# VectorE's steps in another order around the emptying of each bank, and two small moves at the start of a mixture-of-experts kernel

### What is the reference?

```python
def cond(hidden, ids, down_w, down_b, up_w, up_b, ln_g, ln_b):     # per sample: the weights of its profile
    z = relu(einsum('bsh,bhk->bsk', hidden, down_w[ids]) + down_b[ids][:, None])
    y = hidden + einsum('bsk,bkh->bsh', z, up_w[ids]) + up_b[ids][:, None]
    mu, var = mean(y, -1), var(y, -1)
    return (y - mu) * rsqrt(var + 1e-5) * ln_g[ids][:, None] + ln_b[ids][:, None]

def ffn(x, Wm, bm, expert_emb, W1, b1, W2, b2, Wo, bo):
    t = (x @ Wm + bm).reshape(-1, 32)                 # 8 heads of 32 per token
    w = softmax(t @ expert_emb, -1)                   # 16 experts
    topw, topi = top_k(w, 2)
    hmid = gelu(einsum('td,edi->tei', t, W1) + b1)    # every expert, 128 wide, exact gelu
    eo = einsum('tei,eio->teo', hmid, W2) + b2
    sel = take_along_axis(eo, topi[:, :, None], 1)
    return (sel * topw[:, :, None]).sum(1).reshape(x.shape) @ Wo + bo

x = x + ffn(cond(x, ids, ...), ...)                   # x: 16 samples x 256 tokens x 256, float32
```

### What was edited?

VectorE's choice steps are numbered and placed anew: steps 0 and 1 of a sample now follow its logits in group 7 of the pass before, and in groups 2 to 5 the step that empties single bank 1 (finish, scale_ynT, keep_heads) stands ahead of some of the choice steps that were before it. The arithmetic of the steps stays the same; what were steps 6, 7, 8 and 9 are now 8, 6, 9 and 7. Sample 1's logits go to single bank 0 instead of 1. The load of sample 0's second half of parts is issued directly after the first, ahead of the loads of sample 2.

```diff
--- before.py
+++ after.py
@@ -35,9 +35,8 @@
 AHEAD = {"down": 2, "up": 2, "turn": 2, "heads0": 2, "heads1": 2, "logits": 2, "project0": -1, "project1": -1}
 DRAINS = {"down": 1, "up": 1, "turn": 2, "heads0": 1, "heads1": 1, "route": 1, "logits": 1, "project0": 1, "project1": 1, "mix": 1, "experts": 1}
 LATE = {1: ("mix", -1, 1), 5: ("route", 1), 6: ("mix", 0, 0)}
-CHOSEN_IN = {0: (0, 6), 2: (7, 10), 3: (10, 12), 4: (12, 14), 5: (14, 19)}
 FIRST = ((1, "down", 0), (1, "up", 0), (0, "down", 1), (1, "turn", 0), (0, "up", 1), (1, "heads0", 0), (0, "heads1", 0),
-         (1, "logits", 0), (0, "turn", 1), (1, "heads0", 1), (0, "heads1", 1), (1, "logits", 1))
+         (1, "logits", 0), (0, "turn", 1), (1, "heads0", 1), (0, "heads1", 1), (0, "logits", 1))
 
 
 def at_least(eng, sem, value):
@@ -275,6 +274,7 @@
                 sp.dma_start(dst[:], src).then_inc(tail_consts, 16)
             store_first_parts()
             load_parts(0, 0)
+            load_parts(0, 1)
             load_xT(2)
             load_profile(2)
             load_x(2)
@@ -283,7 +283,8 @@
             load_first_wb()
 
             for p in range(SAMPLES):
-                load_parts(p, 1)
+                if p > 0:
+                    load_parts(p, 1)
                 load_wb(p, 1)
                 if p > 0:
                     store_out(p - 1)
@@ -414,7 +415,7 @@
                 nc.scalar.activation(w1_s[:], w1_raw, ACT.Identity).then_inc(w1_high, 1)
 
             def half_angle(s):
-                act.wait_ge(single_drained[1], drained[("logits", s)])
+                act.wait_ge(single_drained[where[("logits", s)]], drained[("logits", s)])
                 at_least(act, choose_step, CHOOSE * (s - 1))
                 nc.scalar.activation(th[s % 2][:], ldiff[s % LRING][:], ACT.Tanh, scale=0.125).then_inc(tanh_ready, 1)
 
@@ -485,12 +486,13 @@
                 nc.vector.tensor_scalar(hT[s % 2][:, o], single[b][:, 0:TOK], bm_s[:, o:o + 1], None, ALU.add).then_inc(single_drained[b], 1)
 
             def logit_differences(s):
-                dve.wait_ge(single_filled[1], filled[("logits", s)])
-                grouped = single[1][:, 0:T2 * HE].rearrange("p (g e) -> p g e", e=EXPERTS)
+                b = where[("logits", s)]
+                dve.wait_ge(single_filled[b], filled[("logits", s)])
+                grouped = single[b][:, 0:T2 * HE].rearrange("p (g e) -> p g e", e=EXPERTS)
                 nc.vector.tensor_reduce(lmax[:], grouped, AX_X, ALU.max).then_inc(lmax_ready, 1)
                 dve.wait_ge(lmax_ready, s + 1)
                 dst = ldiff[s % LRING][:].rearrange("p (g e) -> p g e", e=EXPERTS)
-                nc.vector.tensor_tensor(dst, grouped, wide(lmax), ALU.subtract).then_inc(single_drained[1], 1)
+                nc.vector.tensor_tensor(dst, grouped, wide(lmax), ALU.subtract).then_inc(single_drained[b], 1)
 
             def by_head(t):
                 return t[:].rearrange("p (g e) -> p g e", e=EXPERTS)
@@ -507,7 +509,7 @@
                 if n == 0:
                     if s == 0:
                         dve.wait_ge(tail_consts, 16 * 7)
-                    dve.wait_ge(single_drained[1], drained[("logits", s)])
+                    dve.wait_ge(single_drained[where[("logits", s)]], drained[("logits", s)])
                     last = v.scalar_tensor_tensor(out=t_s[:], in0=diff[:], scalar=0.0, in1=rank_s[:], op0=ALU.is_equal, op1=ALU.mult)
                 if n == 1:
                     after(0)
@@ -525,25 +527,25 @@
                     after(4)
                     last = v.tensor_tensor(by_head(t_q), by_head(t_rest), wide(t_m), ALU.is_equal)
                 if n == 6:
+                    after(5)
+                    last = v.tensor_tensor(t_s[:], t_q[:], rank_s[:], ALU.mult)
+                if n == 7:
+                    after(6)
+                    last = v.tensor_reduce(t_m[:], by_head(t_s), AX_X, ALU.max)
+                if n == 8:
                     dve.wait_ge(tanh_ready, s + 1)
                     last = v.tensor_scalar(e_den[:], th[s % 2][:], -1.0, 1.0, ALU.mult, ALU.add)
-                if n == 7:
-                    after(5)
-                    last = v.tensor_tensor(t_s[:], t_q[:], rank_s[:], ALU.mult)
-                if n == 8:
-                    after(6)
+                if n == 9:
+                    after(8)
                     last = v.reciprocal(e_den[:], e_den[:])
-                if n == 9:
+                if n == 10:
                     after(7)
-                    last = v.tensor_reduce(t_m[:], by_head(t_s), AX_X, ALU.max)
-                if n == 10:
-                    after(9)
                     last = v.tensor_tensor(by_head(t_two), by_head(t_s), wide(t_m), ALU.is_equal)
                 if n == 11:
                     after(10)
                     last = v.tensor_tensor(t_two[:], t_one[:], t_two[:], ALU.add)
                 if n == 12:
-                    after(8)
+                    after(9)
                     last = v.scalar_tensor_tensor(out=e_q[:], in0=th[s % 2][:], scalar=1.0, in1=e_den[:], op0=ALU.add, op1=ALU.mult)
                 if n == 13:
                     after(12)
@@ -569,6 +571,10 @@
                                            t_rz[:].rearrange("p (n a) -> p n a", a=HPT).unsqueeze(3).to_broadcast([P, T2 * CC, HPT, EXPERTS]), ALU.mult)
                 last.then_inc(choose_step, 1)
 
+            def choose(s, first, end):
+                for n in range(first, end):
+                    choose_two(s, n)
+
             def keep_route(s):
                 b = where[("route", s)]
                 dve.wait_ge(single_filled[b], filled[("route", s)])
@@ -629,43 +635,72 @@
             normalise(1)
             low_w1(1)
             logit_differences(0)
-            for n in range(CHOOSE):
-                choose_two(0, n)
+            choose(0, 0, CHOOSE)
             logit_differences(1)
+            choose(1, 0, 2)
             for p in range(SAMPLES + 1):
                 for g in range(BLOCKS):
                     k = BLOCKS * p + g
-                    if k == 1:
-                        keep_route(0)
-                    if g == 2 and real(p - 1) and p < SAMPLES:
-                        keep_mixed(p - 1, 1)
-                    if g == 7 and real(p):
-                        keep_mixed(p, 0)
-                    if g == 6 and real(p + 1):
-                        keep_route(p + 1)
-                    if g == 3 and real(p + 2):
-                        normalise(p + 2)
-                    if real(p + 1) and g in CHOSEN_IN:
-                        for n in range(*CHOSEN_IN[g]):
-                            choose_two(p + 1, n)
-                    if g == 1 and real(p + 2):
-                        residual(p + 2)
-                        statistics(p + 2)
-                    if g in (2, 3) and real(p - 1) and p < SAMPLES:
-                        finish(p - 1, g - 2)
-                    if g == 4 and real(p + 2):
-                        scale_ynT(p + 2)
-                    if g in (5, 6) and real(p + 2):
-                        keep_heads(p + 2, g - 5)
-                    if g == 7 and real(p + 2):
-                        logit_differences(p + 2)
+                    conditioned, chosen, mixed = real(p + 2), real(p + 1), real(p - 1) and p < SAMPLES
+                    if g == 0 and chosen:
+                        choose(p + 1, 2, 7)
+                    if g == 1:
+                        if k == 1:
+                            keep_route(0)
+                        if chosen:
+                            choose(p + 1, 7, 8)
+                        if conditioned:
+                            residual(p + 2)
+                            statistics(p + 2)
+                    if g == 2:
+                        if mixed:
+                            keep_mixed(p - 1, 1)
+                        if chosen:
+                            choose(p + 1, 9, 10)
+                        if mixed:
+                            finish(p - 1, 0)
+                        if chosen:
+                            choose(p + 1, 10, 11)
+                    if g == 3:
+                        if conditioned:
+                            normalise(p + 2)
+                        if mixed:
+                            finish(p - 1, 1)
+                        if chosen:
+                            choose(p + 1, 11, 12)
+                    if g == 4:
+                        if chosen:
+                            choose(p + 1, 12, 13)
+                        if conditioned:
+                            scale_ynT(p + 2)
+                        if chosen:
+                            choose(p + 1, 13, 14)
+                    if g == 5:
+                        if chosen:
+                            choose(p + 1, 14, 15)
+                        if conditioned:
+                            keep_heads(p + 2, 0)
+                        if chosen:
+                            choose(p + 1, 15, CHOOSE)
+                    if g == 6:
```

(26 more changed lines are left out.)

### What does the profiler show before the change?

How to read it: one execution, slowest core, us unless ns; L and a number is a source line. 1 busy time by engine, 2 the same in 40 slices (tenths; PEclk the granted TensorE clock), 3 DMA queues, 4 the chain that set the end, 5 groups by cost and what they waited for, 6 DMA issues and landing times.

```text
span 692.7 us, 10973 instructions
## 1 busy us (share of the span) xinstructions
PE 654.4 (94%) x3944; PEld 337.5 (49%) x3944; DVE 499.7 (72%) x845; ACT 554.8 (80%) x569; POOL 341.4 (49%) x324
## 2 busy tenths in 40 slices
PE   4687999999999999999999999999999999999997
PEld 3443545545454554545545455554544545544442
DVE  1968586877868687786868778686877868677333
ACT  1466888878888888888888888888888888888884
POOL 2215635546554554655445465544546554445452
PEclk9879999999999999999999999999999999999999
DMA  7559897859678684966969496696949768493920
GB/s 202 156 140 228 184 209 156 190 145 214 154 174 208 144 194 141 214 159 145 216 148 204 132 215 173 139 212 149 211 119 216 188 135 199 99 210 96 212 62 16
DMA packets 40055, 116.23 MB, mean 168 GB/s; under 512 B 5954, under 2 KB 26818, under 8 KB 35906
## 3 DMA queue, kind: packets, MB, share of 16 engines
q1 hardware_dynamic: 40002, 115.53, 70.2%
HBM read 100.83 MB, written 14.68 MB: 167 GB/s over the span
## 4 chain that ended last, share of the span: by engine, by line
PE 66%; DVE 22%; issue 5%; DMA 3%; SPq 2%; ACT 2%; DVEq 0%
PE psum L785 28%; PE psum L777 23%; DVE wout L594 5%; DVE yn L471 4%; PE psum L793 3%; PE psum L679 2%; PE psum L739 2%; PE psum L687 2%; DVE ynT L477 2%; ACT hid L425 2%; PE psum L709 2%; PE psum L722 2%; DMA wb<-route_scratch 2%; DVE e_q L550 2%; DVE t_q L562 1%
## 5 line engine op out<-in xcount | busy, mean ns | idle before, releaser
L425 ACT ACTIVATE hid<-psum,b_s 128x1024 f32<-128x1024 f32 x512 | 533.5, 1116 | 104.2 <-PE psum L777 102.6
L777 PE MATMUL psum<-parts,w_s 128*128 128x512 f32 x1024 | 315.1, 430 | 6.8 <-ACT hid L425 3.9
L785 PE MATMUL psum<-hid,w_s 128*32 128x512 f32 x2048 | 254.7, 600 | 6.8 <-DVE hT L485 4.1
L594 DVE SCALAR_TENSOR_TENSOR wout<-psum,b_s,wb 128x512 f32<-128x512 f32 x256 | 190.1, 749 | 93.9 <-PE psum L785 81.2
L777 PEld LDWEIGHTS psum<-parts,w_s 128*128 128x128 f32 x1024 | 180.8, 190 | 121.8 <-ACT hid L425 57.5
L354 POOL TENSOR_TENSOR total<-total,wout 128x512 f32<-128x512 f32 x126 | 167.5, 1351 | 90.5 <-DVE wout L594 90.5
L351 POOL TENSOR_TENSOR total<-wout 128x512 f32<-128x512 f32 x64 | 81.8, 1299 | 158.4 <-DVE wout L594 158.4
L785 PEld LDWEIGHTS psum<-hid,w_s 128*32 128x32 f32 x2048 | 49.1, 108 | 142.8 <-issue 43.7
L334 POOL TENSOR_TENSOR lo<-hT,hi 128x256 fp32r<-128x256 f32 x32 | 23.5, 755 | 28.9 <-ACT hi L397 28.5
L709 PE MATMUL psum<-ynT,wm_s 128*128 128x256 f32 x128 | 34.6, 398 | 1.6 <-DVE ldiff L493 1.6
L454 DVE TENSOR_TENSOR y<-psum,xb 128x512 f32<-128x512 f32 x16 | 11.1, 692 | 33.0 <-PE psum L687 33.0
(11 more groups left out here) (60 smaller groups left out, 422.4 us busy)
## 6 DMA issues: line engine op xcount, KB each, us to landing
wb<-route_scratch SPq DMA_DIRECT2D x124, 512.0 KB, 8.8
parts<-parts_scratch SPq DMA_DIRECT2D x64, 256.0 KB, 6.4
xT<-in_xt SPq DMA_DIRECT2D x16, 256.0 KB, 3.8
pf<-in_prof SPq DMA_DIRECT2D x16, 256.0 KB, 3.9
xin<-in_x SPq DMA_DIRECT2D x16, 256.0 KB, 4.0
parts_scratch<-hi SPq DMA_DIRECT2D x32, 128.0 KB
parts_scratch<-lo SPq DMA_DIRECT2D x32, 128.0 KB
out_rows<-fin SPq DMA_DIRECT2D x15, 256.0 KB, 3.7
```

Source lines behind the costliest of these rows:

```text
L425: nc.scalar.activation(hid[k % 2][:, j], hidden_banks(n), ACT.Gelu, bias=b1_s[:, e:e + 1]).then_inc(gelu_done, 1)
L594: nc.vector.scalar_tensor_tensor(out=wout[:, g, cols], in0=single[h], scalar=b2_s[:, g:g + 1], in1=wb[c][:, g, cols], op0=ALU.add, op1=ALU ...
L777: last = nc.tensor.matmul(hidden_banks(n)[:, cols], w1_s[:, e], parts[c][:, cols], start=True, stop=True)
L785: last = nc.tensor.matmul(single[h][HD * j:HD * (j + 1)], w2_s[:, GROUPS * j + k % GROUPS], hid[k % 2][:, j, h * HALF:(h + 1) * HALF], sta ...
```

### How long did it take before?

| what | value |
|---|---|
| time, median of 3 runs | 693.91 us (693.2 to 694.49) |
| the profiled execution: its own time, its span | 694.44 us, 692.7 us |
| TensorE (PE) busy | 654.4 us, 94% |
| VectorE (DVE) busy | 499.7 us, 72% |
| ScalarE (ACT) busy | 554.8 us, 80% |
| GpSimd (POOL) busy | 341.4 us, 49% |
| share of the chain that ended last | PE 66%, DVE 22%, issue 5%, DMA 3% |
| weighting of one half (L594) | 749 ns mean, x256 |
| granted TensorE clock, mean | 0.990 |

### What did the forecast say?

The prediction took TensorE to bound the kernel, with waits in groups 3, 4 and 5. From 693.9 us it took 2.5 us off at the start and added 1.4 us over 14 passes: 692.8 us, range 689.5 to 697.0.

### Faster or slower?

The kernel needs nearly the same time, 0.30% more.

The changed kernel takes 696.39 us (median of 15 runs, 694.59 to 699.04), the kernel before 693.91 us beside it (15 runs). The ratio is 1.0030, with a 95% interval from 1.0016 to 1.0044. The profiled executions stand the same way: spans of 694.8 and 692.7 us.

What follows compares the result with a forecast made beforehand.

Steps and rivals of the forecast that it cites:

- Groups 3 and 4 gain 0.3 us each by emptying the bank first: Experts' product, groups 3 and 4: TensorE's waits for the bank VectorE empties go, about 0.3 us each, 0.6 us a pass.
- Group 5 loses 0.5 to 0.8 us: Group 5, heads' product to route's transpose: 4.3 to 4.6 us instead of 3.79, so 0.5 to 0.8 us later.
- The wait for keep_heads that the prediction put at 0.5 us: Group 5 before the change: some 0.5 us of the 3.79 us from heads' product to transpose is this wait.
- The rest of the pass stays as it is: Middle pass outside groups 3, 4 and 5: no gain or loss was counted there.
- The start gives 2.5 us: Start of the kernel: loading both parts together and sample 1's logits on the other bank take 2.5 us off.
- The early load of parts: Start: loading both parts together takes away TensorE's 1.9 us wait for parts.
- The transpose's wait behind the weighting: Start: the 1.6 us wait shortens, as weights' rows for sample 0's second half are asked for over 1 us earlier.
- the logits on the other bank: Start, sample 1: the other bank frees TensorE earlier, but the first weighting waits for its load either way; no separate size.
- a loss of 0.1 us a pass: Passes between a gain of 0.1 and a loss of 0.2 us each; taken as 1.4 us lost over 14 passes.
- the time named for the other side: Whole kernel, about 695.7 us: steps 15 to 18 keep 2.37 us, start gives 1 us, 14 passes lose 0.2 us each.

### Why was the prediction wrong?

The main cause of the slower kernel: each middle pass became 0.29 us longer (40.68 to 40.97), because one new wait of TensorE for VectorE and one that grew outweigh the two that were taken away. The new one is in group 5, where the route's transpose now waits 1.03 us for the weighting of half 0, which stands behind steps 15 to 18. The one that grew, from 0.24 to 0.54 us, is in group 0, where the weighting ends later because the steps that now stand there run for longer beside GpSimd's work. With the order of group 5 put back alone the kernel took 692.3 us, with that of group 0 alone 692.3 us, with both 687.5 us, against 696.4 us changed and 693.9 us before. In a pass 0.33 and 0.27 us are gained in groups 3 and 4, 0.54 us are lost in group 5, 0.32 us in group 0 and 0.03 us in the others together.

- **Groups 3 and 4 gain 0.3 us each by emptying the bank first: right.** The stretches fell by 0.33 and 0.27 us. But the 0.27 us of group 4 is a gain only under the new order of group 5; under the old one TensorE's wait for keep_heads (which empties the bank in group 5) was 0.6 us instead of 0.3 and took it back.
- **Group 5 loses 0.5 to 0.8 us, since keep_heads, steps 15 to 18 and the weighting now all stand between the heads' product and the transpose: right.** It lost 0.54 us. (The wait for keep_heads that the prediction put at 0.5 us was 0.31 us; its sum did not use it.) The lower end of the range was the right one: step 18 took 0.61 us after 1.14 before, when GpSimd's additions to xin were over.
- **The rest of the pass stays as it is: the step that failed.** The prediction added up groups 3, 4 and 5 and left out group 0 without a reason, although the change moves two steps out of it into group 7 and one into it. It looks harmless by count, five steps for six. Those five took 4.27 us and the six 4.0 us: three of the five ran beside GpSimd's operations and took 1.09, 1.39 and 0.89 us, where of the six the disturbed ones took 0.88, 0.93 and 0.74 us. TensorE's next early product already followed half 1's weighting closely, so the delay was paid in full, 0.32 us a pass and some 4 us in all. Without it the measured terms make a gain of 0.06 us a pass, and the kernel with group 0's order put back alone took 692.3 us, faster than the kernel before. With GpSimd's addition to xb cut to 8 columns, and VectorE's order left as changed, this loss was gone and the kernel took 690.9 us; that shows that the company of this addition is enough to make the loss, not that the other stretched steps have no part.
- **The start gives 2.5 us: too large.** With both of its moves undone the kernel took 697.9 us, so they give 1.5 us. The early load of parts took away the wait of 1.9 us. The transpose's wait behind the weighting, which was to shrink as well, fell only from 1.64 to 1.45 us. The first weighting, however, came later, at 48.49 us after 47.50, and the logits on the other bank let TensorE start sample 2's down no earlier (36.96 us after 36.56). The two kernels' profiles already stood 0.7 us apart at 20 us, ahead of both moves, and TensorE's granted clock was not the same in them. From 20 to 40 us, where TensorE waited often and was busy 12.1 us before and 11.8 us after, it changed between its levels of 1.2 and 2.4 GHz, and the mean was 0.72 of full speed before and 0.83 after; from 40 to 60 us it was 0.93 and 1.00. So these profiles alone do not give the size of the gain; the 1.5 us rest on the kernel's time and on its first pass, 41.69 us against 43.13 us with the moves undone.

The sum with the measured terms: the route's transpose of sample 1 came at 66.73 us after 68.38, a gain of 1.65 us; from there to the end 0.34 us in group 0 of the first pass, 0.29 us in each of 12 passes and nothing in the last ones make 3.8 us; together 2.1 us more than before, which is the difference of the two spans (694.8 and 692.7). The prediction had a loss of 0.1 us a pass in place of 0.29 and a gain of 2.5 us at the start in place of 1.65, and so forecast a faster kernel, 692.8 us. The measured 696.4 us lies inside the range that was given (689.5 to 697.0), and near the time named for the other side, 695.7 us, but that is luck: the prediction reached that time by a heavier loss in group 5 and not by group 0.

### What carries over to other kernels?

When an in-order engine's steps are put in another order, draw up the sum for every stage from which a step leaves or into which one comes, also where the count of steps falls: what matters is when the step that frees a buffer ends. Before a bank is emptied first, see what then stands between that point and the next release; here 0.60 us in two groups was bought with 0.54 us in the next. With that group and group 0 left in their old order, the rest of the change made the kernel 1.0% faster than before. Place steps with two SBUF operands by the other engine's timetable as well, for what moves there can push later steps beside GpSimd's work: in group 5, steps of 0.7 us moved into VectorE's idle time gave 0.22 us, as the last step then took 1.09 us instead of 0.61.

### What did the runs show of the hardware?

The same step of VectorE on 128 x 256 elements took very different times by its place beside GpSimd's work. Step 13 took 1.40 us in one middle pass before and 0.42 us after, from the timelines of VectorE:

```profile
344.39 1.40 DVE L550 TENSOR_TENSOR e_q<-e_q 128x256 f32<-128x256 f32 x1
```

```profile
346.23 0.42 DVE L552 TENSOR_TENSOR e_q<-e_q 128x256 f32<-128x256 f32 x1
```

Step 3 took 0.74 us before and 1.39 us after, step 18 took 1.14 us and 0.61 us. The choice steps affected read two operands from SBUF; reductions beside the same work kept 0.42 us, and the weighting, which reads one operand from PSUM, kept a mean of 0.75 us. Two operands are not a condition for it, though: the normalisation of y (yn<-y,mv,rstd), which takes one large operand from SBUF, took 0.40 us for one half near the start of the kernel before, and 0.81 and 1.36 us for the two halves in a middle pass, beside GpSimd's additions to total. A disturbed step ended shortly after GpSimd's operation: step 3 of the changed kernel at 367.29 us, with GpSimd's pair of additions over at 367.00. GpSimd pays too: its two additions to xin took 1.92 us before and 1.45 us after. By the page "SBUF — State Buffer" of the Trainium skill, section "Who interferes with whom", only the port pair that VectorE and GpSimd share causes contention between the engines in SBUF. With GpSimd's addition to xb cut to 8 columns, the step that ran beside it (step 5) fell from 0.89 to 0.42 us, which shows the overlap as the cause for this step; for the others it is read from the timelines, and no run here shows the port itself.
